# A mixture-of-experts block: the shared expert in two halves, with the combine beside the second, and a scatter with eight DMAs in flight

### What is the reference?

```python
x = x + layernorm(attention(layernorm(x)))
inp = layernorm(x)
t = w_norm * inp * rsqrt(mean(inp * inp) + EPS)
w_topk, sel = top_k(softmax(t @ w_router), 4)
# buf: the tokens of each expert, up to CAP = 256
y = einsum('ecf,efh->ech', silu(buf @ w_gate) * (buf @ w_up), w_down)
out = zeros.at[tok].add(y[expert, slot] * weight)
sh = silu(t @ sw_gate) * (t @ sw_up) @ sw_down
out = out + sigmoid(t @ w_shared_gate) * sh
x = x + layernorm(inp + out)
```

### What does the change do?

The shared expert handles only chunks 0 and 1 (`SHARED_FIRST = 2`) before the experts; a new stage `finish_tokens` replaces the combine and handles chunks 2 and 3, with the gathers, weighted sums, norms and stores of all tiles placed between its chunks. It loads its tokens again from DRAM and transposes them, and loads the shared weights a second time. In it GpSimd subtracts the low parts of the weights. The scatter keeps eight DMAs in flight with a place of its own for each token that does not fit. In the last block of attention fewer steps are added up on GpSimd. Semaphores of earlier stages are cleared after routing.

```diff
+SHARED_FIRST, SCATTERS = 2, 8
@@ attention
     added = [[i for i in range(steps_in[b]) if i % QT != QT - 1 or i == steps_in[b] - 1] if qc else []
              for b, (g, qc) in enumerate(blocks)]
+    added[-1] = [i for i in added[-1] if i < steps_in[-1] - QT - 2]
@@ shared_expert, gpsimd
+            for n in range(NT * K):
+                if n >= SCATTERS:
+                    pool.wait_ge(ids_in[n % SCATTERS], 16 * (n // SCATTERS))
+                    hold(pool, held)
+                pool.indirect_dma_start(
+                    ids_dram, bass.IndirectOffsetOnAxis(ap=places[:, n:n + 1].bitcast(U32), axis=0),
+                    token[:, n // K:n // K + 1], None).then_inc(ids_in[n % SCATTERS], 16)
@@ shared_expert, tensor
             def gate_and_up(f, b, c):
                 if c == 0:
+                    pe.wait_ge(w_split, f * 3 + 2)
...
             def tile(f, b, last=False):
-                for c in range(NQ):
-                    if c < NQ - 1:
+                for c in range(NC):
+                    if c < NC - 1:
                         gate_and_up(f, b, c + 1)
                     elif not last:
                         gate_and_up(f + 1, 1 - b, 0)
@@ shared_expert, vector
             def tile(f, b, last=False):
-                for c in range(NQ):
-                    following = (f, c + 1) if c < NQ - 1 else None if last else (f + 1, 0)
+                for c in range(NC):
+                    following = (f, c + 1) if c < NC - 1 else None if last else (f + 1, 0)
                     if following:
                         hidden_full(*following)
                     accumulate(f, c, range(0, QT // 2))
                     if following:
                         hidden_lo(*following)
                     accumulate(f, c, range(QT // 2, QT))
-                    if c == 1 and not last:
-                        split_weights(1 - b, f + 1)
+                    if not last:
+                        split_weights(1 - b, f + 1, slice(2 * c, 2 + c))
@@ finish_tokens, in place of combine
+    CHUNKS = range(SHARED_FIRST, NQ)
+    NC = len(CHUNKS)
+    N = NFS * NC
+    XB, YB, OB, CB = 4, 3, 4, 2
+    adds_at = {1 + t * (N - 4) // (NT - 1): t for t in range(NT)}
+    ready_at = {**{t: s + 1 for s, t in adds_at.items() if t < AT0},
+                **{AT0 + j: N - NC + j // QT for j in range(TILES)}}
+    turn = sorted(range(NT), key=lambda t: (ready_at[t], t))
...
+        @block.gpsimd
...
+            weights_lo(0, slice(0, 3))
+            t = k = 0
+            for n in range(N):
+                if n // NC + 1 < NFS:
+                    weights_lo(n // NC + 1, (slice(0, 2), slice(2, 3))[n % NC])
+                while k < NT and ready_at[turn[k]] < n:
+                    deviation(k)
+                    k += 1
+                while t < NT and (t < YB or adds_at.get(n - 1) == t - YB):
+                    gather(t)
+                    t += 1
...
+        @block.vector
...
+            for n in range(N):
+                if n + 1 < N:
+                    hidden_full(n + 1)
+                accumulate(n, range(0, QT // 2))
+                if n + 1 < N:
+                    hidden_lo(n + 1)
+                accumulate(n, range(QT // 2, QT))
+                if n in adds_at:
+                    add_experts(adds_at[n], range(K))
+                while done < k and ready_at[turn[done]] + 1 < n:
+                    result(done)
+                    done += 1
+                while k < NT and ready_at[turn[k]] == n:
+                    moments(k)
+                    k += 1
+            while done < NT:
+                result(done)
+                done += 1
```

More of the change, by code:

```diff
@@ L852, in layer_norms @@
         mean_sq = m.sb("c_mean_sq", [P, NB])
-        held = m.sem("c_held")
+        held = signals.sem("c_held")
         ob, tp, lg = m.ps("c_o", [P, NB, C]), m.ps("c_tp", [P, 2, KC, P]), m.ps("c_lg", [P, 2, 512])
[L855 to L872, removed]
+        wo_in, w_in = signals.sem("c_wo_in"), signals.sem("c_w_in")
+        ctx_in, x_in = ([signals.sem(f"c_{n}_in{b}") for b in range(NB)] for n in ("ctx", "x"))
+        o_ready = signals.sem("c_o_ready")
+        negmean_done = signals.sem("c_negmean_done")
+        o_centred_done = signals.sem("c_o_centred_done")
+        x1_done = signals.sem("c_x1_done")
+        x1_kept = signals.sem("c_x1_kept")
+        h_kept = signals.sem("c_h_kept")
+        h_done, sq_done = signals.sem("c_h_done"), signals.sem("c_sq_done")
+        stats_done, mv_done = signals.sem("c_stats_done"), signals.sem("c_mv_done")
+        var_ready, rstd_ready = signals.sem("c_var_ready"), signals.sem("c_rstd_ready")
+        xf_done = signals.sem("c_xf_done")
+        xf_stored = [signals.sem(f"c_xf_stored{b}") for b in range(NB)]
+        turned = signals.sem("c_turned")
+        turn_copied = signals.sem("c_turn_copied")
+        xft_kept = signals.sem("c_xft_kept")
+        lg_ready = signals.sem("c_lg_ready")
+        lg_copied = signals.sem("c_lg_copied")
         block = ctx.enter_context(nc.Block())
@@ L1084, in gate_and_up_products, with route @@
     return last
-def route(nc, before_dram, logits, best, slots, shared_gate, loads, splits, xfT, first_split, first_banks):
+def route(nc, signals, before_dram, logits, best, slots, places, shared_gate, loads, splits, xfT, first_split, first_banks):
     with ExitStack() as ctx:
@@ L1218, in shared_tile, with shared_expert @@
             sw_up.rearrange("(k p) f -> p k f", p=P)[:, :, ds(col, P)], sw_down[ds(col, P), :])
[L1221 removed]
+def shared_expert(nc, signals, sw_gate, sw_up, sw_down, raw, first_split, gp, up, ids_dram, y_dram, xfT, places,
                   shared_gate, acc, tables, tokens_dram, ids, ids_first, xg_first):
@@ L1361, in _ @@
                 for b in range(2):
-                    for c in range(NQ):
+                    for c in range(NC):
                         hidden(i * 2 + b, c)
-                        if c == 1:
-                            split_weights(1 - b, i + b)
-            for c in range(NQ):
+                        split_weights(1 - b, i + b, slice(2 * c, 2 + c))
+            for c in range(NC):
                 hidden(LAST, c)
@@ L1378, in _, with split_weights @@
                 dve.sem_inc(w_in[b], 1)
-            def split_weights(b, f):
-                for n, (of_raw, of_split) in enumerate(zip(raw[b], split[b])):
+            def split_weights(b, f, which):
+                for n, (of_raw, of_split) in list(enumerate(zip(raw[b], split[b])))[which]:
                     dve.wait_ge(w_hi, f * 3 + (n + 1))
@@ L1696, in combine @@
     with ExitStack() as ctx:
         m = Mem(nc, ctx)
[L1698 to L1703, removed]
-        veps, rstd = m.sb("f_veps", [P, NB]), m.sb("f_rstd", [P, NB])
@@ L1705, in combine @@
[L1705 to L1713 removed]
+        raw = [[m.sb(f"g_wg_raw{b}", [P, KC, P]), m.sb(f"g_wu_raw{b}", [P, KC, P]), m.sb(f"g_wd_raw{b}", [P, C])]
+               for b in range(2)]
@@ new lines, in finish_tokens @@
+        split = [[m.sb(f"g_wg{b}", [P, 2, KC, P], F32R), m.sb(f"g_wu{b}", [P, 2, KC, P], F32R),
+                  m.sb(f"g_wd{b}", [P, 2, C], F32R)] for b in range(2)]
+        xT = m.sb("g_xT", [P, 2, KC, NC * QC], F32R)
+        silu, hid_full = m.sb("g_silu", [P, 2, QC]), m.sb("g_hid_full", [P, 2, QC])
+        hid = m.sb("g_hid", [P, 2, 2, QC], F32R)
+        yk = [m.sb(f"g_y{b}", [P, K, C]) for b in range(YB)]
+        centred, o = m.sb("g_centred", [P, CB, C]), m.sb("g_tokens_out", [P, OB, C])
@@ new lines, in finish_tokens @@
+        tokens = o
+        stats, mv = m.sb("g_stats", [P, NT, 6]), m.sb("g_mv", [P, NT, 2])
+        negmean, veps, rstd = m.sb("g_negmean", [P, NT]), m.sb("g_veps", [P, NT]), m.sb("g_rstd", [P, NT])
+        gp, up, dp = m.ps("g_g", [P, 2, QC]), m.ps("g_u", [P, 2, QC]), m.ps("g_d", [P, QT, C])
+        tokens_in = [m.sem(f"g_tokens_in{b}") for b in range(XB)]
+        turned, x_hi, x_split = m.sem("g_turned"), m.sem("g_x_hi"), m.sem("g_x_split")
+        w_in = [m.sem(f"g_w_in{b}") for b in range(2)]
@@ new lines, in finish_tokens @@
+        w_hi, w_split = m.sem("g_w_hi"), m.sem("g_w_split")
+        gu_ready, silu_done, hid_done = m.sem("g_gu_ready"), m.sem("g_silu_done"), m.sem("g_hid_done")
+        hid_hi, hid_split = m.sem("g_hid_hi"), m.sem("g_hid_split")
+        down_ready, down_used = m.sem("g_down_ready"), m.sem("g_down_used")
+        y_in, y_added = [m.sem(f"g_y_in{b}") for b in range(YB)], m.sem("g_y_added")
+        stats_done, mv_done, var_ready = m.sem("g_stats_done"), m.sem("g_mv_done"), m.sem("g_var_ready")
@@ new lines, in finish_tokens, with _, load_tokens, load_weights @@
+        mean_ready, rstd_ready = m.sem("g_mean_ready"), m.sem("g_rstd_ready")
+        centred_done, out_ready = m.sem("g_centred_done"), m.sem("g_out_ready")
+        held, held_dve = m.sem("g_held"), m.sem("g_held_dve")
+        out_stored = [m.sem(f"g_out_stored{b}") for b in range(OB)]
+        block = ctx.enter_context(nc.Block())
```

(218 more changed lines are left out.)

216 lines of the change are left out of this document (78 added, 138 removed).

### Where does the old version spend its time?

One profiled execution on the slowest core, in us unless ns is written; L12 is line 12 of the kernel. 1 busy time (PEld: TensorE's weight loads), 2 busy tenths in 40 slices (PEclk: granted clock), 3 DMA queues, 4 the chain that ended last, 5 costly groups with the idle time before them and its releaser, 6 DMA issues. The chain is left out here.

```text
span 1888.3 us, 26646 instructions
## 1 busy us (share of the span) xinstructions
PE 1587.3 (84%) x8721; PEld 1161.4 (62%) x8722; DVE 1157.1 (61%) x2028; ACT 831.1 (44%) x1629; POOL 987.3 (52%) x656
## 2 busy tenths in 40 slices
PE   6996898889888889479489999999799999999400
PEld 5775444444444443135368888887799999999400
DVE  7876887787687784057665555555555555555366
ACT  5663445555465556223312122121566666666201
POOL 2431166677667758725413211110677777776475
PEclk9998898999999999787589999999999999999755
DMA  4546411240320000052110110200667677776365
GB/s 169 178 157 167 95 43 43 59 97 24 76 60 24 23 12 7 10 177 92 57 41 18 20 30 17 61 27 3 225 231 245 230 247 229 241 235 215 100 197 171
DMA packets 125709, 205.57 MB, mean 109 GB/s; under 512 B 13176, under 2 KB 65656, under 8 KB 125624
## 3 DMA queue, kind: packets, MB, share of 16 engines
q1 hardware_dynamic: 104456, 148.48, 27.0%
q0 software_dynamic: 12288, 33.60, 5.6%
q10 hardware_dynamic: 8896, 22.62, 3.1%
HBM read 157.93 MB, written 46.74 MB: 108 GB/s over the span
## 5 line engine op out<-in xcount | busy, mean ns | idle before, releaser
L743 ACT ACTIVATE probs<-ring 128x512 f32<-128x512 f32 (+3 forms) x640 | 304.2, 540 | 256.8 <-PE ring L691 245.7
L782 DVE TENSOR_REDUCE tops<-ring 128x1 f32<-128x512 f32 (+3 forms) x640 | 348.3, 602 | 109.1 <-PE ring L675 107.2
L654 POOL TENSOR_TENSOR sums<-sums,probs 128x2048 f32<-128x2048 f32 (+3 forms) x96 | 361.7, 3768 | 44.6 <-ACT probs L743 33.4
L691 PE MATMUL ring<-q_stack,k_stack 114*128 114x512 f32 (+1 forms) x480 | 184.4, 403 | 12.8 <-DVE tops L782 8.0
L675 PE MATMUL ring<-k_stack,q_stack 112*128 112x512 f32 (+2 forms) x480 | 175.4, 390 | 17.7 <-DVE tops L782 15.8
L1296 POOL DMA_INDIRECT ids_scratch<-s_token,s_slot x64 | 64.4, 1006 | 211.3 <-DMA ids_scratch<-s_token,s_slot 204.8
L691 PEld LDWEIGHTS ring<-q_stack,k_stack 114*128 114x128 f32 x480 | 91.1, 194 | 126.6 <-ACT probs L743 49.6
L702 PE MATMUL pv<-probs,v 128*32 128x512 f32 (+3 forms) x1280 | 160.0, 574 | 4.9 <-ACT probs L743 4.3
L1550 PE MATMUL e_gu<-e_xgT,e_wg 128*128 128x256 f32 (+1 forms) x1152 | 152.1, 282 | 6.0 <-POOL e_wu L1515 6.0
L1515 POOL TENSOR_TENSOR e_wu<-e_wu_raw,e_wu 128x704 fp32r<-128x704 f32 x64 | 108.0, 1708 | 90.3 <-ACT e_wu L1592 90.3
L1550 PE MATMUL e_gu<-e_xgT,e_wu 128*128 128x256 f32 (+1 forms) x1152 | 150.9, 280 | 0.0
(11 more groups left out here) (187 smaller groups left out, 2881.2 us busy)
## 6 DMA issues: line engine op xcount, KB each, us to landing
e_wg_raw<-in_w_gate SPq DMA_DIRECT2D x32, 704.0 KB, 4.3
e_wu_raw<-in_w_up SPq DMA_DIRECT2D x32, 704.0 KB, 5.7
y_scratch<-e_y ACTq DMA_DIRECT2D x32, 512.0 KB, 6.3
e_wd_raw<-in_w_down SPq DMA_DIRECT2D x31, 512.0 KB, 4.8
k_stack<-k_scratch SPq DMA_DIRECT2D x42, 256.0 KB
q_stack<-q_scratch SPq DMA_DIRECT2D x36, 256.0 KB, 4.7
q_scratch<-a_hilo SPq DMA_DIRECT2D x32, 256.0 KB, 2.5
k_scratch<-a_hilo SPq DMA_DIRECT2D x32, 256.0 KB, 2.4
```

Of the source, the lines that this page charges most:

```text
L654: pool.tensor_tensor(sums[:, :, q0:QC], so_far[:, :, q0:QC], probs[s % PROBS][:, :, q0:QC], ALU.add)\
L691: pe.matmul(out[:, q0:QC], kst[g % 2][kt // QT][0:S_ROWS, j, kt % QT * P:(kt % QT + 1) * P], qst[qc][0:S_ROWS, j, q0:QC], start=True, stop ...
L743: act.activation(probs[s % PROBS][:, j, q0:QC], ring[bank_of["scores", s, j]][:, q0:QC], ACT.Exp, scale=scale).then_inc(exp_done, 1)
L782: dve.tensor_reduce(tops[:, blocks[b][0] % 2, qt, j, kc:kc + 1], ring[bank_of["max", n]][:, 0:w], AX.X, ALU.max).then_inc(max_done, 1)
```

### What were the times without the change?

| quantity | value |
|---|---|
| time, median of 3 runs | 1886.69 us |
| profiled execution | 1890.24 us, span 1888.3 us |
| TensorE busy over the span | 1587.3 us (84%) |
| VectorE busy | 1157.1 us (61%) |
| GpSimd busy | 987.3 us (52%) |
| 1000 to 1300 us (shared expert): TensorE busy, granted clock | 300.0 us, 1.00 |
| 840 to 960 us (norms, routing): granted clock in 40 us windows | 0.75, 0.71, 0.59 |
| 1800 to 1889 us (combine): TensorE, VectorE, GpSimd busy | 0.0, 57.9, 57.0 us |
| scatter: 64 issues | 64.4 us busy, 211.3 us idle before them |

### What was predicted before the run?

The shared expert was taken as bound by TensorE, its products following without a gap. From 1887 us, -17 (attention) -115 (combine) +12 (preparation) +2 (slow clock) +17 (tail) +34 (stalls) +6 (VectorE) gave 1826 us, range 1797 to 1848.

### What happened to the run time?

Faster: a run takes 1.2% less time than it did.

The changed kernel takes 1864.31 us (median of four runs, 1857.58 to 1865.83) beside 1885.89 us for the kernel before (now also four runs): a ratio of 0.988, with a 95% interval of 0.986 to 0.990. It is 21.6 us faster, where 61 us were forecast, and lies above the forecast range of 1797 to 1848 us. The profiled execution of the changed kernel was the fastest of its four (1857.58 us, span 1855.8 us), and that of the kernel before took 1890.24 us; so the two spans differ by 32.5 us, more than the medians, and the table is read for where time went rather than for its sum.

The account below looks back on a forecast made before the run.

Parts of the forecast that it names:

- Attention's end: Last attention block: seven of twelve GpSimd adds stay, ending near 775 instead of 793 us, about when TensorE finishes: -17 us.
- The scatter: Beside the shared expert's first half: with eight DMAs in flight, some 80 us instead of 275, to be covered by that half.
- The combine of 115 us: Kernel's end, from 1773.3 us: the combine goes, its gathers, sums and norms running on engines beside the products: -115 us.
- 12 us of preparation: Start of the second half: loads, transposes and splits before the first product, about +12 us.
- a tail of 17 us: Kernel's end, in the combine's place: four moments, eight results and the last store, +17 us.
- 2 us of slow clock: In the combine's place, beside the loads, transposes and splits: a slow clock costing +2 us.
- A new stall: First half: VectorE splits next gate and up weights after chunk 0's accumulates; TensorE waits 3.4 us, ten times, +34 us.
- a far rival: Both halves: stalls pull the clock to 0.8, 370 us of products take 92 us more, 1918 us; slower kernel 0.03.
- In the second half VectorE is nearly full: Second half: GpSimd splits earlier, but VectorE has about 9 us of work in the busiest chunks: +6 us.
- that have room beside the products: Second half: the combine's gathers, sums and norms run on engines with room beside the products, so its 115 us go.
- The sum of products stays the same: Shared expert: halving moves 22 chunks of about 8.4 us behind the experts, leaving the sum of products the same.

Follow-up runs that it names:

- four other kernels: The changed kernel with one edit each: GpSimd's subtractions cut, 1843.12 us; centring, results and stores later, 1854.13; last attention block as before, 1879.78; one scatter DMA, 1950.23.

### Why the forecast of 1826 us was too low

The main cause of the small gain is the order of VectorE's work in the first half of the shared expert, the chunks ahead of the experts. It split the next tile's weights behind the accumulates, so TensorE stopped ten times for 3.19 us and then ran slow. With those two instructions moved ahead, and nothing else changed, the kernel took 1810.85 instead of 1864.31 us: 53.5 us. The second cause is the second half, behind the experts: its 22 chunks lost 27.6 us beyond the 8.16 us that each needs undisturbed, mostly to subtractions put on GpSimd.

The forecast named both losses and made both too small. It had 34 of the 53.5 us and 6 of the 27.6, and these two account for most of the 38 us by which it was too low.

Point by point:

- *Attention's end, where GpSimd makes seven additions instead of twelve, -17 us.* Right: with all twelve put back the kernel took 1879.78 us, so this is worth 15.5 us. It is most of the 21.6 us measured.
- *The scatter, with eight DMAs in flight, takes some 80 us and so fits under the first half.* Right: its issues ran for 84 us, from 943.4 us on, and with one DMA in flight the kernel took 1950.23 us. The 275 us given for the scatter before were read short: its 64 issues spanned 299 us, since another 21 us of waiting stood before the steps between issues.
- *The combine of 115 us goes; 12 us of preparation and a tail of 17 us come.* Right: 11.0 and 19.1 us were measured. (The wait of 5.5 us for loads that the forecast cites stood before a cast of the shared expert's weights, not of routed ones.) The 2 us of slow clock at the start of the second half did not come: its first twelve products took 3.00 us, beside 2.88 for twelve undisturbed.
- *A new stall, TensorE waiting 3.4 us for split weights ten times, +34 us.* The wait and its size were right: ten of 3.19 us, 32 us. The step that failed is its price: the products behind each wait were taken to run at full speed. The gate products behind eight of the ten waits took 4.6 to 5.5 us for twelve instead of 2.96, which adds 17 us in the profiled execution; in four other kernels with the same waits they were slow behind nine or all ten, 18 to 21 us. From 992 to 996 us, behind one of the waits, the granted clock read 0.50, the level of 1.2 GHz. Over the first half it read 0.90, a mean of the two levels, and 1.00 once the waits were gone. The forecast did name that mechanism, but only as a far rival in which all 370 us of products run at 0.8. It is no rival of the stall but a part of it, and it hit only the products right behind the wait. The Trainium skill ("TensorE: Matmul & The Clock Gate", section "HAM oscillation — how this bites in real kernels") describes a loop whose waits let the clock fall again each time, so that each group starts slow; the trace agrees for eight waits of ten, with 4.6 to 5.5 us in place of 2.96.
- *In the second half VectorE is nearly full, +6 us.* This step failed by its size: 27.6 us were lost. The forecast's 9 us of VectorE work in a busy chunk is what the durations of the kernel before come to (0.75 us for a weighted sum of expert rows), where GpSimd had gathers and one-column operations beside the sums. In the new stage GpSimd subtracts the low parts of weights, 128x512 each, between the gathers, and 13 of the 64 sums met such subtractions and took 1.7 to 4.4 us; the mean of 64 rose to 1112 ns. With 27 of the 33 subtractions cut to one column the mean fell to 768 ns and the kernel to 1843.12 us, 21.2 us less. Its second half then lost 6.2 us, as much as was forecast. The accumulates, which read one input from PSUM, took at most 747 ns, also beside such subtractions. The Trainium skill ("SBUF — State Buffer", section "Who interferes with whom") says that a VectorE instruction with two inputs in SBUF shares a read interface with GpSimd, as an exclusive lock; the trace agrees, since the sums, with both inputs in SBUF, were stretched and the accumulates, with one in PSUM, were not.
- *Engines "that have room beside the products".* True of their busy time, not of their queues. ScalarE held the silu of a finished chunk back behind a centring that waited for VectorE, 7.1 us in one chunk, and weight loads stood behind stores in the sync queue, so that ScalarE waited 15.7 us for them. With centring, results and stores later in their queues the kernel took 1854.13 us, 10.2 us less. This overlaps with the point before: both feed the same wait of TensorE, 11.2 us for the hidden layer, which fell to 3.6 us with the subtractions cut and to 0.6 us with the queues reordered.
- *The sum of products stays the same.* Nearly: a chunk of the unrolled second half takes 8.16 us, one of the looped first half 8.34 us, 22 times 0.18 = 4 us less.

With the measured sizes the sum closes: 1826 + 19.5 (stalls 53.5, not 34) + 21.6 (second half 27.6, not 6) - 4.0 (shorter chunks) - 2 (no slow start) - 1 (preparation) + 2.1 (tail) + 1.5 (attention) - 1.1 (the kernel before took 1885.9, not 1887) = 1862.6 us, beside 1864.31 measured. Some terms are differences of medians and some are read from one execution, so that it closes this well is partly luck. The edits were measured one at a time; that the three which shorten the kernel would together give the sum of their gains was not tried.

### What carries over to other kernels?

A loop with fewer chunks per weight tile has less time between the moment a tile's weights are wanted and the moment they can be made ready: check the program order of the engine that prepares them, not its busy share, and price a TensorE wait with the slower products that follow it. When a stage is laid beside another, take durations with two SBUF inputs from a stretch in which the same neighbours run, and look at what stands behind each wait in an in-order queue. A change of several parts should be timed part by part: here one line of attention brought 15.5 of 21.6 us, and a misplaced split hid 53.5 us.

### What did the runs show of the hardware?

Subtractions of GpSimd that follow each other at once hold one weighted sum of VectorE through all of them. The timeline of the changed kernel, where three came in a row, the first starting 0.01 us after the sum:

```profile
1655.75 4.35 DVE L1939 SCALAR_TENSOR_TENSOR acc<-g_y,best,acc 128x512 f32<-128x512 f32 x1
1655.76 1.30 POOL L1792 TENSOR_TENSOR g_wd<-g_wd_raw,g_wd 128x512 fp32r<-128x512 f32 x1
1657.01 1.29 POOL L1792 TENSOR_TENSOR g_wg<-g_wg_raw,g_wg 128x512 fp32r<-128x512 f32 x1
...
1658.25 1.29 POOL L1792 TENSOR_TENSOR g_wu<-g_wu_raw,g_wu 128x512 fp32r<-128x512 f32 x1
```

The sum ended at 1660.1 us, 0.56 us after the third subtraction: it was not let in between them. The same holds for all 13 stretched sums of this kernel: each ended 0.55 or 0.56 us after the end of a subtraction.

Waits of one length did not always have one price. In the profiled execution of the changed kernel, waits of the same 3.19 us in the first half were followed twice by products at full speed (3.06 and 3.07 us for twelve, granted clock 1.00), four times by twelve slow ones (5.48 to 5.49 us, granted clock 0.50) and four times by some slow ones (about 4.6 us). In four other kernels with the same ten waits at most one of them was followed by products at full speed.
